# Edge attention of a two-layer graph network: node scores spread in one product of 48 columns, four batches ahead

**Trace summary.** How to read it: one execution, slowest core, us unless ns; L and a number is a source line. 1 busy time by engine, 2 the same in 40 slices (tenths; PEclk the granted TensorE clock), 3 DMA queues, 4 the chain that set the end, 5 groups by cost and what they waited for, 6 DMA issues and landing times. The chain is left out here.

```text
span 2182.9 us, 30657 instructions
## 1 busy us (share of the span) xinstructions
PE 1974.4 (90%) x9562; PEld 1293.2 (59%) x9562; DVE 1271.4 (58%) x2703; ACT 748.1 (34%) x1988; POOL 1067.1 (49%) x1101
## 2 busy tenths in 40 slices
PE   7999956999999986899676999999999899999999
PEld 3455533545444445799544777767778656656565
DVE  7697527787878766333465777777787712121211
ACT  4422211212121222344345555555552332333322
POOL 6688867777777720323356777766763300000000
PEclk9999978999999997899897999999999999999999
DMA  4046633333334415322237777777873000000000
GB/s 138 27 122 119 121 70 107 101 101 102 102 103 105 104 41 189 120 71 71 91 130 236 223 216 221 221 222 206 221 205 118 1 0 10 1 10 10 1 10 9
DMA packets 116887, 233.32 MB, mean 107 GB/s; under 512 B 27615, under 2 KB 71782, under 8 KB 114038
## 3 DMA queue, kind: packets, MB, share of 16 engines
q0 software_dynamic: 53808, 151.72, 25.0%
q1 hardware_dynamic: 62918, 79.64, 13.0%
HBM read 190.44 MB, written 40.68 MB: 106 GB/s over the span
## 5 line engine op out<-in xcount | busy, mean ns | idle before, releaser
L2204 POOL DMA_INDIRECT rows_g<-g_table,row_src x352 | 337.9, 960 | 163.6 <-issue 101.2
L2556 PE MATMUL p_ag<-rows_g,oh_g 128*128 128x260 f32 x1408 | 379.5, 406 | 38.5 <-DVE rows_g L2310 31.8
L920 POOL DMA_INDIRECT rows<-h_table,row_rel x352 | 347.7, 988 | 114.8 <-issue 104.9
L2556 PEld LDWEIGHTS p_ag<-rows_g,oh_g 128*128 128x128 f32 x1408 | 254.4, 195 | 88.3 <-issue 60.8
L2923 DVE SCALAR_TENSOR_TENSOR x<-p_yf,cw_f,x 128x256 f32<-128x256 f32 (+1 forms) x160 | 66.4, 477 | 280.1 <-PE p_yf L3083 280.1
L397 POOL DMA_INDIRECT slot_table<-rec_f,dst_i x140 | 181.4, 1296 | 42.2 <-issue 42.2
L2310 DVE TENSOR_TENSOR rows_g<-rows_g,p_e 128x2048 f32<-128x2048 f32 x88 | 200.5, 2279 | 0.0
L1218 PE MATMUL p_agg<-rows,oh 128*128 128x256 f32 x704 | 178.2, 392 | 0.0
L1218 PEld LDWEIGHTS p_agg<-rows,oh 128*128 128x128 f32 x704 | 126.9, 190 | 52.5 <-issue 34.9
L1058 DVE TENSOR_TENSOR fT<-a_sb,p_sel 128x512 f32<-128x512 f32 x200 | 128.3, 683 | 45.1 <-PE p_sel L1269 44.9
L3083 PE MATMUL p_yf<-f,h_f 128*128 128x256 f32 (+1 forms) x640 | 147.2, 384 | 0.8 <-ACT h_f L2975 0.8
(11 more groups left out here) (510 smaller groups left out, 3471.4 us busy)
## 6 DMA issues: line engine op xcount, KB each, us to landing
h_table<-h_out SPq DMA_DIRECT2D x20, 1024.0 KB, 6.2
where_g<-d_table SPq DMA_DIRECT2D x88, 128.0 KB, 4.3
w<-in_L_ffn_W SPq DMA_DIRECT2D x16, 512.0 KB, 9.8
y_table<-yb_g SPq DMA_DIRECT2D x47, 128.0 KB, 1.7
rows<-h_table,row_rel POOLq DMA_INDIRECT x352
rows_g<-g_table,row_src POOLq DMA_INDIRECT x352
g_table<-row SPq DMA_DIRECT2D x20, 260.0 KB, 2.6
f<-in_L_ffn_W SPq DMA_DIRECT2D x16, 256.0 KB, 5.9
```

What stands on the lines that cost most here:

```text
L920: pool.indirect_dma_start(rows[:, r, j], None, st.h_rows, bass.IndirectOffsetOnAxis(ap=st.row_rel[:, at:at + 1], axis=0)).then_inc(gathere ...
L2204: pool.indirect_dma_start(rows[:, r, j], None, st.g_table, bass.IndirectOffsetOnAxis(ap=st.row_src[:, at:at + 1], axis=0)).then_inc(gather ...
L2556: last = pe.matmul(p_a[:, k % NS, h, 0:HALF], oh[:, r, j], rows[:, r, j, h * HALF:(h + 1) * HALF], start=j % w == 0, stop=j % w == w - 1)
```

**Starting point.**

| what | us |
| --- | --- |
| median of 3 runs (2185.74 to 2196.23) | 2187.21 |
| profiled execution, its own time | 2184.62 |
| its span | 2182.9 |
| edge stage, first gather issued | 1154.02 |
| edge stage, last gather issued | 1631.7 |
| edge stage, last sum's addition ends | 1652.1 |
| VectorE busy in 1400 to 1600 | 154.88 of 200 |
| TensorE busy in 1400 to 1600, clock granted 0.97 | 186.63 of 200 |
| share of the DMA engines busy in 1400 to 1600 | 0.77 |

**Reference program.**

```python
xn = _layernorm(x, axis=-1)
h = jnp.einsum('ni,hio->nho', x, W)            # 8 heads of 64
s_src = jnp.einsum('nho,ho->nh', h, a_src)
s_tgt = jnp.einsum('nho,ho->nh', h, a_tgt)
e = s_src[src] + s_tgt[tgt]
e = jnp.where(e >= 0, e, NEG_SLOPE * e)
m = jax.ops.segment_max(e, tgt, num_segments=n)
ex = jnp.exp(e - m[tgt])
denom = jax.ops.segment_sum(ex, tgt, num_segments=n)
alpha = ex / (denom[tgt] + 1e-16)
out = jax.ops.segment_sum(h[src] * alpha[:, :, None], tgt, num_segments=n)
```

**Modification.** One product of 48 columns replaces three of 16 that accumulated; ScalarE copies 192 columns instead of 64, and VectorE adds the three parts with two more operations for each batch. Spreads run four batches ahead instead of three; the rings of the one-hots and nodes have 5 entries and that of the spread scores 3. ScalarE's order is exponents first, then the copy; the first weighing comes before the second scores, and the constant `one` is made ahead of the exponentials with another function. In the stage before, `invert` (the reciprocal of the deviation) comes ahead of the copies of the previous group.

```diff
@@ stage before (front1), VectorE
                 measure(lo, hi)
+                invert(n)
                 if n:
                     for t in range(*GROUPS[n - 1]):
                         take(t)
-                invert(n)
@@ attend
     RING = 6
-    NR = 4
+    NR = 5
+    NN = 3
+    AHEAD = 4
@@
-        n_sb = sb("n_g", [P, 2, BATCH, NC])
+        n_sb = sb("n_g", [P, NN, BATCH, 3, NC])
@@ VectorE
             def scores(s):
                 dve.wait_ge(n_taken, s + 1)
                 dve.wait_ge(gathered[s % RING], 16 * BATCH * (s // RING + 1))
-                n = n_sb[:, s % 2]
+                link(dve.tensor_tensor(n_sb[:, s % NN, :, 0], n_sb[:, s % NN, :, 0], n_sb[:, s % NN, :, 1], ALU.add))
+                link(dve.tensor_tensor(n_sb[:, s % NN, :, 0], n_sb[:, s % NN, :, 0], n_sb[:, s % NN, :, 2], ALU.add))
+                n = n_sb[:, s % NN, :, 0]
@@
             scores(0)
+            weigh(0)
             added, tiles = 0, []
@@
-                weigh(s)
+                if s:
+                    weigh(s)
@@ ScalarE
             def take_n(s):
                 act.wait_ge(n_ready, s + 1)
-                if s >= 2:
-                    act.wait_ge(score_ready, s - 1)
-                nc.scalar.copy(n_sb[:, s % 2], p_n[:, 0:EX].rearrange("p (j c) -> p j c", j=BATCH)).then_inc(n_taken, 1)
+                if s >= NN:
+                    act.wait_ge(score_ready, s - NN + 1)
+                nc.scalar.copy(n_sb[:, s % NN].rearrange("p j k c -> p (j k c)"), p_n[:, 0:3 * EX]).then_inc(n_taken, 1)
@@
+            nc.scalar.activation(one[:, :], st.iota_p[:, 0:1], ACT.Abs, bias=1.0, scale=0.0)
             for h in range(H):
                 nc.scalar.activation(z[:, :, h], s3[:, :, h], ACT.Exp, bias=st.z_bias[:, h:h + 1], scale=st.z_scale[:, h:h + 1]).then_inc(z_ready, 1)
-            nc.scalar.activation(one[:, :], st.iota_p[:, 0:1], ACT.Identity, bias=1.0, scale=0.0)
@@
-            one_hot(0)
             act.wait_ge(split, 1)
             nodes(0)
             nodes(1)
             take_n(0)
             nodes(2)
             take_n(1)
-            one_hot(1)
+            nodes(3)
             exponents(0)
-            nodes(3)
-            for s in range(2, 4):
+            one_hot(0)
+            take_n(2)
+            nodes(4)
+            for s in range(1, 4):
                 one_hot(s)
             for s in range(NBATCH):
-                if s + 2 < NBATCH:
-                    take_n(s + 2)
                 if s + 1 < NBATCH:
                     exponents(s + 1)
+                if s + NN < NBATCH:
+                    take_n(s + NN)
@@ TensorE
-                for k in range(3):
-                    last = pe.matmul(p_n[:, j * NC:(j + 1) * NC], ohT[:, s % NR, j], node[:, s % NR, j // WIDTH[s], k],
-                                     start=k == 0, stop=k == 2)
+                last = pe.matmul(p_n[:, j * 3 * NC:(j + 1) * 3 * NC], ohT[:, s % NR, j],
+                                 node[:, s % NR, j // WIDTH[s]].rearrange("p k c -> p (k c)"), start=True, stop=True)
@@
-            for s in range(3):
+            for s in range(AHEAD):
                 for j in range(BATCH):
                     spread(s, j)
@@
-                    if s + 3 < NBATCH:
-                        spread(s + 3, j)
+                    if s + AHEAD < NBATCH:
+                        spread(s + AHEAD, j)
```

**Outcome.** New time over old: 1.0082, so slower.

The changed kernel takes 2204.42 us (median of 10 runs, 2198.85 to 2212.07) against 2186.69 us before (10 runs): the ratio is 1.0082, 95% interval 1.0063 to 1.0100, so it is 17.7 us slower. The profiled execution has a span of 2197.1 us (2182.9 before).

The account below looks back on a forecast made before the run. The prediction took GpSimd's gathers, at 5.0 us a batch, to become the edge stage's bound in place of TensorE. It counted 2187 - 32 (edge stage) - 4 (stage before) = 2151 us, range 2136 to 2172.

Parts of the forecast that it names:

- the gathers become the bound: Edge stage: TensorE at about 4.7 us and VectorE at 4.65 fall below GpSimd's 5.0 us a batch; 39.5 us of waits gainable.
- The inverse no longer stands behind the previous group's scores: Stage before the edge stage: ends 20.9 us of waits for scores and ScalarE's 18.9 us for the inverse; counted 4 us.
- One product of 48 columns saves 0.12 us a column: TensorE's spreads in the edge stage: a little under half of 0.22 us a column remains, saving 0.5 us a batch.
- Spreading earlier ends the waits between VectorE and TensorE: Edge stage: should end most of VectorE's 64.8 us waiting for copied scores and TensorE's 20.8 us waiting for VectorE.
- VectorE gets two operations of 0.2 us: Edge stage: two more small additions raise VectorE's busy time from 4.2 to 4.65 us a batch, below GpSimd's 5.0 us.
- uneven batches: Edge stage: VectorE at 93% busy with uneven batches keeps some 8 us of the 39.5 us gain.
- The tail from the last gather's issue to the last addition: End of the edge stage: the tail behind the last gather shortens by a few us.
- The way to the other side: Edge stage rival: VectorE's chained additions and narrow batches make it the bound at about 5.5 us, ending at 2190 us.

**Why the prediction was wrong.**

The prediction was 2151 us, in a range of 2136 to 2172, with slower by over 0.5% at 3 in 100. The kernel got 17.7 us slower, 2186.7 to 2204.4 us. The step that failed is the one by which the gathers become the bound: it let VectorE's additions take at most 8 us of the gain, because VectorE's mean busy time of 4.65 us a batch stays below the gathers' 5.0, and it had no term for what ScalarE's new order piles up. The main cause of the loss is two costs that the change itself brings into the edge stage, each of about 20 us, and together more than its gain:

- **VectorE's two additions.** Leaving them out of the changed kernel gave 2184.2 us instead of 2204.4; putting the one product of 48 columns with its two additions into the old kernel alone gave 2206.4 against 2185.8.
- **A pile on ScalarE.** The ring of 5 node entries moves the four node copies of each single-column batch into the round (ScalarE's work for one batch) that also takes the query features, 3.5 us of ScalarE in one piece, and TensorE stands still behind it (12.8 us in the 400 from 1200 to 1600; none before), and VectorE waits for the query features (9.7 us; none before). Taking the query features one round earlier gave 2184.9 us instead of 2204.4, and nothing in the old kernel (2185.8 against 2184.7), where the two were in different rounds.

Without both, the changed kernel takes 2161.2 us, 24.7 us under the 2185.9 of the kernel before on the same chip. That kernel adds only one of the three parts of each score; with all of them added, the best of these runs is the 2184.9 us, level with the kernel before. The costs are separate: the additions cost 20.2 us with the pile there (2204.4 - 2184.2) and 23.7 without it (2184.9 - 2161.2), the pile 19.5 us with the additions there (2204.4 - 2184.9) and 23.0 without them (2184.2 - 2161.2). So the rest of the change gains about 25 us, 11 less than the forecast's 36: in the traces 22.2 in the edge stage (498.1 to 475.9 us) and 5.0 in the stage before. The two costs of some 43 us together turn it into a loss of 18. How the 22.2 us are shared between the merged product and the new order is not shown: no run has the new order with three products and without the pile.

Step by step:

- *The inverse no longer stands behind the previous group's scores, 4 us.* Right. That stage went from 88.2 to 83.5 us, 4.7 us shorter, and ScalarE's waits for the inverse went from 18.9 to 5.1 us.
- *One product of 48 columns saves 0.12 us a column, 0.5 us a batch.* Mis-sized. Where TensorE runs without waits at full clock, a column (its sums and its spread) starts every 1.04 us before and every 0.99 us after: 0.05 us. The forecast took the short products' busy time, 0.22 us a column, for time that they take from TensorE's stream, and half of it for saved. In the time the merging shows no gain: with everything else of the change in place, the pile too, and the additions gone, the kernel took 2181.7 us with three products and 2184.2 us with one. Compared at the same clock (the table below) one product is 0.4 to 0.7 us faster in eight batches; TensorE's slower stretches, more frequent in that kernel, take it back. TensorE's need fell by 0.2 us a batch, not 0.5.
- *Spreading earlier ends the waits between VectorE and TensorE.* It failed, and this is the step where the pile was missed. The wait for the copied scores did go from VectorE's score line (64.8 us in 400 before), but VectorE now waits 53.7 us for TensorE's sums, TensorE 12.8 us for the copy, and 26.8 us for the weighed rows instead of 20.8. The forecast looked at what deeper rings allow, not at which round each piece of ScalarE's work then falls into.
- *VectorE gets two operations of 0.2 us; at 4.65 us of 5.0 it stays below the bound.* The price was nearly right: 217 and 234 ns, 0.52 us in all with the waits between them, against 0.4 to 0.45. So was the mean, 163.15 us of 200, or 4.64 us a batch. What failed is the use of a mean of busy time. VectorE and TensorE hand work to each other: TensorE fills the sums, VectorE adds them and only then weighs the next rows. Behind a single-column batch VectorE is the longer side, and TensorE's longest wait for the weighed rows went from 2.3 us on average (20.8 us in 9 waits) to 3.0 (26.8 in 9). Time added there is not taken from VectorE's idle time elsewhere. The forecast set 8 us aside for uneven batches; the additions cost 20.2 to 23.7.
- *The gathers become the bound, so the 39.5 us that they wait is the gain.* It did not come about: those waits rose to 64.5 us. As a measure of the loss and the gain it was the right row: without additions and pile it fell to 23.4 us. The tail from the last gather's issue to the last addition hardly moved (20.5 to 20.0 us), where a few us were counted.
- *The way to the other side named in the forecast*, VectorE as the bound through its chained additions, was half of what happened; the forecast took it to end at 2190 us.

TensorE's clock took a part too. This is a view of two-microsecond windows of the changed kernel (busy time of each engine, then the granted clock):

```profile
1378.00:1380.00 2.00, 1.63 (x10) 1.10 (x8) 1.86 (x8) 0.00 (x0) 1.39 (x3) 1.00 0.76 202
1380.00:1382.00 2.00, 0.00 (x0) 0.00 (x0) 2.00 (x3) 0.00 (x0) 1.68 (x2) 0.88 0.61 186
1382.00:1384.00 2.00, 1.40 (x3) 1.18 (x4) 1.86 (x7) 1.41 (x7) 1.41 (x2) 0.50 0.72 231
1384.00:1386.00 2.00, 2.00 (x7) 1.41 (x6) 2.00 (x3) 1.21 (x4) 1.43 (x2) 0.50 0.97 278
1386.00:1388.00 2.00, 2.00 (x7) 1.43 (x6) 1.73 (x6) 0.32 (x2) 0.00 (x0) 0.50 0.84 269
1388.00:1390.00 2.00, 2.00 (x11) 1.62 (x10) 0.00 (x0) 0.00 (x0) 0.00 (x0) 0.91 0.04 13
```

TensorE idles 3 us for the weighed rows of the batch behind the single-column one, and then works through some 7 us at the lower of its two levels (0.5, that is 1.2 GHz) although it is busy. Before the change the same place has a shorter wait and about 3.4 us at 0.5 (the granted clock of the three windows from 1378 to 1384 us is 0.91, 0.50 and 0.74). The page "TensorE: Matmul & The Clock Gate" of the Trainium skill says under "What's actually happening" that the clock is either 1.2 or 2.4 GHz, nothing between; the trace agrees (0.50 and 1.00 in the windows, other values only where one ends).

The edge stage repeats itself every eight batches, so the time of eight batches shows what such stretches cost. The table has it in us, by the length of the stretch at the lower level within the eight. The last column is the time at that level from the first weighing to the 81st, worked out from the granted clock of each eight and its length:

| kernel | no stretch | short, 3.4 | long, 6.8 | at the lower level in 80 batches |
| --- | --- | --- | --- | --- |
| before | 42.5 | 44.2 | - | 43.5 |
| before, with the one product and its additions | 43.9 | 45.6 | 46.8 | 53.9 |
| changed | 43.9 | 45.4 | 46.7 | 57.9 |
| changed, without the additions | 43.1 | 44.5 | - | 46.1 |
| changed, query features one round earlier | - | 44.3 | - | 49.4 |
| changed, with both of these edits | 41.3 to 42.0 | 43.1 | - | 27.7 |
| changed, with three products, no additions | 43.5 | 45.2 | - | 30.8 |

Down each column the costs stand at the same clock: in eight batches with a short stretch the additions cost 0.9 to 1.2 us, the pile 1.1 to 1.4. With no stretch the changed kernel is still 1.4 us slower than the kernel before (one such eight in each), so the loss is not the clock's alone. The rest of their some 20 us each comes by way of the clock: between the changed kernel and the one with both edits lie 30 us at the lower level, which at half speed is up to 15 of the 43 us, an estimate from the last column.

The length of the wait ahead of a stretch does not tell what follows. In the changed kernel it is 3.0 us in every eight and the stretches are 3.4 and 6.8 us by turns; with the query features one round earlier it is still 3.0 us, and all are 3.4. With three products put back it is 2.3 us, and every second eight has no stretch at all. No run changed the clock by itself, and what decides between them stays open.

The Trainium skill, page "VectorE: DVE Perf Modes", section on the TRN2 errata, gives a float addition of N columns as (N + 151) / 0.96 ns; for 64 columns that is 224 ns, an estimate by that page, and the trace has 217 and 234 ns. By the same rule 32 columns take 191 ns, an estimate again, and the traces have 189 to 193 ns for VectorE's score operations of that width: half the columns cost little less. A batch thus bought 0.2 us of TensorE (0.05 us for each of its four columns) with 0.52 us of VectorE.

**What to carry to other kernels.**

Where a few engines hand batches to each other in a ring, compare chains and not mean busy times: find the step where an engine waits for the other's chain (here the batch with four sums) and ask whether the change adds to that chain. When a ring gets deeper, write out which work then falls into the same round on each in-order engine; here one entry more made a pile that cost 20 us, and moving one piece of work by one round took it away. When a change has several parts, time them one by one: here a gain of about 25 us was hidden behind two costs of some 20 each. And compare the parts at the same clock: one product instead of three looked worthless in the whole time and was worth half a us in eight batches.

**What the runs showed of the hardware that was not expected.**

- Three short bf16 products with the same weights (16 columns each) and one of 48 columns cost TensorE nearly the same between two float products: 1.04 against 0.99 us for the column they belong to. In the profile their busy time for 288 and 278 columns was 64.6 and 52.4 us, which is no measure of what they take from the stream.
- A node copy of 0.23 us on ScalarE, whose source is chosen by a tile number read just ahead of it, comes every 0.64 us: 0.41 us of each is "issue", idle in the profile, and none of ScalarE's later work starts in it. Four of them are 2.1 us from the first start to the last end, with 0.9 us busy.
- Stalls of TensorE of 2.3 to 3.0 us, once in eight batches, were followed by nothing, 3.4 us or 6.8 us at half clock. Stalls of the same 3.0 us led to 3.4 us in one eight and to 6.8 in the next, which made eight batches 45.4 and 46.7 us long.
